# Feed-forward of a mixture-of-experts block: one TensorE semaphore update per chunk, the down projection two chunks back, and one bank for the transposes

**Trace summary.** The page is one execution under the profiler, slowest core; times in us unless marked ns, Lnnn a source line. Parts: engine busy times, 40 slices in busy tenths (PEclk is TensorE's granted clock), DMA queues, the critical chain, the costliest instruction groups (busy, mean ns, idle before and its releaser), DMA issues. The chain is left out here.

```text
span 809.0 us, 33669 instructions
## 1 busy us (share of the span) xinstructions
PE 686.8 (85%) x13562; PEld 559.6 (69%) x13562; DVE 514.7 (64%) x1623; ACT 371.7 (46%) x546; POOL 430.2 (53%) x483
## 2 busy tenths in 40 slices
PE   4489999998989889898998999977999999999100
PEld 2267767766767677676767777766999999999100
DVE  7635666656666475565755667764779676766167
ACT  2133343343434334243343433323767777777048
POOL 8520343644435344354443545436777777777745
PEclk8989999999999999999999999998999999999655
DMA  5884435434445244542445425203433443332197
GB/s 152 217 263 120 120 108 149 133 90 125 139 119 137 72 135 129 130 133 77 136 119 141 127 82 135 63 17 86 126 94 105 149 115 105 107 107 81 53 348 276
DMA packets 84025, 103.56 MB, mean 128 GB/s; under 512 B 15936, under 2 KB 70592, under 8 KB 83872
## 3 DMA queue, kind: packets, MB, share of 16 engines
q1 hardware_dynamic: 75232, 83.57, 36.0%
q0 software_dynamic: 8640, 17.84, 6.8%
HBM read 60.12 MB, written 40.79 MB: 125 GB/s over the span
## 5 line engine op out<-in xcount | busy, mean ns | idle before, releaser
L760 DVE TENSOR_REDUCE neg_max<-score_ps 128x16 f32<-128x1024 f32 x109 | 133.4, 1224 | 144.5 <-PE score_ps L1166 141.8
L281 POOL DMA_INDIRECT slots<-rows_sb,slot_at x128 | 127.1, 993 | 145.3 <-PE o_ps L1219 120.5
L672 ACT ACTIVATE prob<-scoret_ps 128x1024 f32<-128x1024 f32 x112 | 114.6, 1023 | 178.9 <-PE scoret_ps L1166 178.9
L537 POOL DMA_INDIRECT results<-scaled_sb,result_at x142 | 136.2, 959 | 43.1 <-issue 34.5
L1203 PE MATMUL scoret_ps<-max_rows,half 128*64 128x512 bf16 x448 | 68.9, 386 | 27.7 <-DMA max_rows<-maxt_sb 25.6
L1219 PE MATMUL o_ps<-v_sb,prob 128*32 128x18 f32 x7168 | 88.8, 187 | 2.4 <-issue 1.6
L1219 PEld LDWEIGHTS o_ps<-v_sb,prob 128*32 128x32 f32 x7168 | 75.6, 110 | 13.9 <-issue 6.3
L705 ACT CAST w_slot<-wgu_sb 128x1024 fp32r x71 | 74.6, 1051 | 0.4 <-issue 0.3
L1166 PE MATMUL scoret_ps<-blocks,stack 128*64 128x256 f16 x920 | 72.3, 278 | 0.0
L1186 PE MATMUL scoret_ps<-bias_hl,fold 128*64 128x512 f16 x448 | 69.8, 391 | 1.9 <-issue 1.1
L1166 PE MATMUL score_ps<-blocks,stack 128*64 128x256 f16 x872 | 68.4, 278 | 3.0 <-DMA blocks<-scratch 3.0
(11 more groups left out here) (177 smaller groups left out, 1500.3 us busy)
## 6 DMA issues: line engine op xcount, KB each, us to landing
scratch<-qk_hl SPq DMA_DIRECT2D x128, 128.0 KB
stack<-scratch SPq DMA_DIRECT2D x32, 512.0 KB, 4.3
blocks<-scratch SPq DMA_DIRECT2D x128, 128.0 KB, 4.3
xin<-slots SPq DMA_DIRECT2D x71, 130.0 KB
blocks<-results SPq DMA_DIRECT2D x16, 512.0 KB, 6.0
x_sb<-in_x SPq DMA_DIRECT2D x16, 256.0 KB
out<-y_sb SPq DMA_DIRECT2D x16, 256.0 KB, 3.8
results<-scaled_sb,result_at POOLq DMA_INDIRECT x142, 2.4
```

Source lines behind the costliest of these rows:

```text
L281: nc.gpsimd.indirect_dma_start(slots, bass.IndirectOffsetOnAxis(ap=slot_at[:, k % 2, n:n + 1], axis=0), rows_sb[:, k % 2, n // TT, n % TT, ...
L537: pool.indirect_dma_start(results, bass.IndirectOffsetOnAxis(ap=result_at[s % RBUF][:, t:t + 1], axis=0), scaled_sb[:, s % RBUF, t, :], No ...
L672: act.activation(prob[:, (par + u) % 2, :], scoret_ps[:, :, :].rearrange("p b c -> p (b c)"), ACT.Exp).then_inc(exp_done, 1)
L760: dve.tensor_reduce(neg_max[:, par, v, :], ps[:, :, :].rearrange("p b (h k) -> p (b h) k", k=W), AX_X, ALU.max, negate=True).then_inc(max_ ...
```

**Timings so far.**

| | us |
|---|---|
| median time of 3 runs | 809.88 |
| profiled execution, its own time | 810.7 |
| its span | 809.0 |
| PE busy of each 20 us, 660 to 740 | 20.00 |
| DVE busy of 20 us, 680 to 700 | 13.90 |
| ACT busy of 20 us, 680 to 700 | 15.08 |
| POOL busy of 20 us, 680 to 700 | 15.12 |
| first result scatter issued by POOL | 576.37 |
| last PE work in 740 to 760 | about 752 |

**Computes.**

```python
def reference(x, Wq, bq, Wk, bk, Wv, bv, Wo, bo, pos_bias, router_w, w_gate, w_up, w_down):
    # x: (32, 256, 128) f32; attention in windows of 64 tokens, stride 32, 16 heads of 8
    x = layernorm(x + attention(x))
    xt = x.reshape(-1, 128)                              # 8192 tokens
    topk_vals, topk_idx = top_k(xt @ router_w.T, 2)      # 8 experts, 2 for each token
    g = sigmoid(topk_vals)
    g = g / (g.sum(-1, keepdims=True) + 1e-10)
    out = zeros_like(xt)
    for e in range(8):
        ge = sum(where(topk_idx == e, g, 0), -1)
        h = silu(xt @ w_gate[e]) * (xt @ w_up[e])        # 128 -> 256
        out += ge[:, None] * (h @ w_down[e])             # 256 -> 128
    return layernorm(x + out)
```

**Patch.** The four semaphores that TensorE raised in a chunk (gate, up, transposes, y) become one, `chunk_ps`, raised once at the end of each iteration. In iteration s TensorE now does y of chunk s - 2, then gate and up of s, then the transposes of s + 2. Silu, the product and the high part of an iteration all wait for that one update, and so does the scaling of y. The transposes always go to bank 1, also behind chunk 15, and wait for the low part of the chunk before.

```diff
-        def turned_ps(s):
-            return bank[1 if s < 2 * HT * HBUF or s % 2 else 0][:, 0:HALF]
...
                 def weights_in(s, e):
-                    after(act, up_ps, s + 1 - WBUF)
+                    after(act, chunk_ps, s + 1 - WBUF)
...
                 def high(s):
-                    act.wait_ge(xt2_ps, s + 1)
-                    after(act, up_ps, s + 1 - HBUF)
+                    if s < 2:
+                        act.wait_ge(xt2_ps, s + 1)
+                    else:
+                        act.wait_ge(chunk_ps, s - 1)
...
                 def silu(s):
-                    act.wait_ge(gate_ps, s + 1)
+                    act.wait_ge(chunk_ps, s + 1)
...
                 def low(s):
                     dve.wait_ge(x_high, s + 1)
-                    after(dve, up_ps, s + 1 - HBUF)
...
                 def hidden(s):
                     dve.wait_ge(silu_done, s + 1)
-                    dve.wait_ge(up_ps, s + 1)
-
-                    after(dve, y_ps, s + 1 - HBUF)
+                    dve.wait_ge(chunk_ps, s + 1)
...
                 def scale(s):
-                    dve.wait_ge(y_ps, s + 1)
+                    dve.wait_ge(chunk_ps, s + 1 + LATE)
...
                 def turn(s):
-                    if s < 2 * HT * HBUF:
-                        after(pe, x_low, s)
-                    elif s == 2 * HT * HBUF:
-                        pe.wait_ge(chain, LINKS * (STEPS - 1) + 12)
-                    else:
-                        pe.wait_ge(x_low, s - 1)
+                    after(pe, x_low, s)
...
-                e_of = None
-                for s in range(SLOT_CHUNKS):
+                e_of = []
+                for s in range(SLOT_CHUNKS + LATE):
                     if s == FIRST:
                         pe.wait_ge(tables, 2)
-                    e_before, e_of = e_of, table_value(pe, expert_at, s, E - 1)
-                    gate_up(s)
+                    if s < SLOT_CHUNKS:
+                        e_of.append(table_value(pe, expert_at, s, E - 1))
+                    if s >= LATE:
+                        last = down(s - LATE, e_of[s - LATE])
+                    if s < SLOT_CHUNKS:
+                        last = gate_up(s)
...
                     if s + 2 < SLOT_CHUNKS:
-                        turn(s + 2)
-                    if s:
-                        down(s - 1, e_before)
-                down(SLOT_CHUNKS - 1, e_of)
+                        last = turn(s + 2)
+                    last.then_inc(chunk_ps, 1)
```

More of the change, by code:

```diff
@@ L242, in build @@
         fill_made, tables_begun = sem("fill_made"), sem("tables_begun")
-        gate_ps, up_ps, silu_done, h_done = sem("gate_ps"), sem("up_ps"), sem("silu_done"), sem("h_done")
-        y_ps, scaled, result_out = sem("y_ps"), sem("scaled"), [sem(f"result_out{n}") for n in range(RBUF)]
+        chunk_ps, silu_done, h_done = sem("chunk_ps"), sem("silu_done"), sem("h_done")
+        scaled, result_out = sem("scaled"), [sem(f"result_out{n}") for n in range(RBUF)]
         final_in = [sem(f"final_in{n}") for n in range(AHEAD)]
@@ L707, in high @@
                 def high(s):
-                    act.wait_ge(xt2_ps, s + 1)
-                    after(act, up_ps, s + 1 - HBUF)
+                    if s < 2:
+                        act.wait_ge(xt2_ps, s + 1)
+                    else:
+                        act.wait_ge(chunk_ps, s - 1)
                     settle(act)
-                    act.copy(x_hi[:, s % HBUF, :], turned_ps(s)).then_inc(x_high, 1)
+                    act.copy(x_hi[:, s % HBUF, :], bank[1][:, 0:HALF]).then_inc(x_high, 1)
                 def silu(s):
-                    act.wait_ge(gate_ps, s + 1)
+                    act.wait_ge(chunk_ps, s + 1)
                     after(act, h_done, s - 1)
@@ L1007, in low @@
                     dve.wait_ge(x_high, s + 1)
-                    after(dve, up_ps, s + 1 - HBUF)
                     settle(dve)
-                    dve.tensor_tensor(x_lo[:, s % HBUF, :], turned_ps(s), x_hi[:, s % HBUF, :].bitcast(F32),
+                    dve.tensor_tensor(x_lo[:, s % HBUF, :], bank[1][:, 0:HALF], x_hi[:, s % HBUF, :].bitcast(F32),
                                       ALU.subtract).then_inc(x_low, 1)
@@ L1281, in step @@
                         if u == NU and last:
-                            turn(0)
+                            turn(0).then_inc(xt2_ps, 1)
                         if u >= 2:
@@ L1300, in turn @@
                     pe.wait_ge(load_in[s % XBUF], 16 * (s // XBUF + 1))
-                    if s < 2 * HT * HBUF:
-                        after(pe, x_low, s)
-                    elif s == 2 * HT * HBUF:
-                        pe.wait_ge(chain, LINKS * (STEPS - 1) + 12)
-                    else:
-                        pe.wait_ge(x_low, s - 1)
+                    after(pe, x_low, s)
                     for q in range(HT):
-                        last = pe.transpose(turned_ps(s)[:, q * P:(q + 1) * P], xin[:, s % XBUF, q, 0:DM], ident[:, :])
-                    last.then_inc(xt2_ps, 1)
+                        last = pe.transpose(bank[1][:, q * P:(q + 1) * P], xin[:, s % XBUF, q, 0:DM], ident[:, :])
+                    return last
                 def gate_up(s):
@@ L1317, in gate_up @@
                     b, w = s % HBUF, s % WBUF
-                    for n, signal in ((0, gate_ps), (1, up_ps)):
+                    for n in range(2):
                         for hh in range(2):
@@ L1324, in gate_up @@
                             last = pe.matmul(out_ps, w_slot[:, w, 0, cols], x_hi[:, b, :], start=False, stop=True)
-                        last.then_inc(signal, 1)
+                    return last
                 def down(s, e):
@@ L1336, in down @@
                                              start=(c == 0), stop=(c == 1))
-                    last.then_inc(y_ps, 1)
+                    return last
                 for k in range(2):
@@ L1356, in _ @@
                 all_steps(pe, step)
-                turn(1)
+                turn(1).then_inc(xt2_ps, 1)
                 pe.wait_ge(tables, 1)
-                e_of = None
-                for s in range(SLOT_CHUNKS):
+                e_of = []
+                for s in range(SLOT_CHUNKS + LATE):
                     if s == FIRST:
                         pe.wait_ge(tables, 2)
-                    e_before, e_of = e_of, table_value(pe, expert_at, s, E - 1)
-                    gate_up(s)
+                    if s < SLOT_CHUNKS:
[4 more added lines that the diff above has]
+                        last = gate_up(s)
                     if s == 0:
```

**Estimate beforehand.** The prediction took GpSimd's queue of result scatters to set the end, with TensorE full in the feed-forward stage. A start 3 us later gave 809.9 + 3.0 = 812.9 us, range 810.3 to 818 us.

**Outcome.** New time over old: 1.0143, so slower.

The changed kernel takes 820.7 us (median of 10 runs, 811.96 to 824.41) where the kernel before takes 808.9 us (10 runs, 803.64 to 811.36). The ratio is 1.0143, with a 95% interval from 1.0107 to 1.0179: slower. The ratio leaves out the run of 824.41 us, which counts as slow. The profiled execution has a span of 820.1 us.

The account below looks back on a forecast made before the run.

Parts of the forecast that it names:

- TensorE is busy, GpSimd sets the end, and a backlog hides part of TensorE's losses: Feed-forward: TensorE never idles; GpSimd's 142 scatters set the end, only shifts of its queue or TensorE losses above 12 us show.
- Nothing is gained by fewer updates: TensorE's semaphore updates: the change removes updates, not matmuls, and no gap behind an update is seen; a gain of nothing.
- About 3 us are lost at the start: Stage start: late products and TensorE losses delay neg_top by 3 us, and with GpSimd's queue full the end moves 3 us.
- The ring costs 0 to 0.15 us per chunk, mostly hidden: Steady chunks: transposes, silu, product, low part, next transposes take 2.57 against 2.55 us; 0 to 0.15 us per chunk, mostly hidden.
- the opposite risk: Steady chunks: a ring costing 0.25 us per chunk outruns GpSimd's backlog, 818 us; no chance of its own given (slower: 0.56).

**Why the prediction was wrong.**

The forecast was slower, 812.9 us with a range from 810.3 to 818; measured were 820.7 us against 808.9.

**The main cause.** The register load of the expert number came to stand between TensorE's transposes and y, and the transposes' wait for the low part of the chunk before came close in front of it. TensorE's sequencer reads the number only when the low part is there, and y starts 1.03 us behind it in the chunks shown, 1.02 to 1.24 us in others. In the trace the wait's record ends 0.09 us behind the low part, the load starts 0.16 us behind it, and 0.65 us pass from the load to the next instruction. Through the late common update, a low part hangs on the transposes one iteration before. So y delays the transposes behind it, these a low part, and that the y of two chunks later, a ring over two chunks: y to the next transposes 2.43 us (682.82 to 685.25), transposes to the end of the low part 2.12 (682.23 to 684.35), low part to y 1.03 (681.79 to 682.82). The sum is 5.58 us; the two chunks took 5.58 us, where they took 5.09 before. With the load moved ahead of the wait and the rest left as it was, chunks took 2.55 us and the kernel 810.56 us (ratio 1.0025, interval 0.9985 to 1.0065). With the load done twice the last term became 1.68, the sum 6.23, and two chunks took 6.23 us in the median; the kernel took 837.6 us (one run). Of the 11.8 us by which the scatters' span grew, 3.0 were left with the load moved.

**TensorE is busy, GpSimd sets the end, and a backlog hides part of TensorE's losses: right.** VectorE's scaling, which follows TensorE, runs from 573.51 to 752.54 us before and from 573.28 to 772.83 after, 20.5 us longer. GpSimd's last scatter ended only 11.8 us later against its first. From the end of the scaling to the last chunk's first scatter it was 13.1 us before and 3.3 after, which hid 9.8 us of TensorE's loss; from the start of the first scaling to the first scatter it was 2.86 us before and 1.85 after, 1.0 us less. 20.5 - 9.8 + 1.0 = 11.7, and 11.76 with the hundredths. (The forecast put the end of TensorE's work near 752.8 us; its last y ends at 751.7, and 752.54 is the end of the scaling. Nothing hangs on the difference.)

**Nothing is gained by fewer updates: not contradicted.** With the updates for gate, up and y put back into the changed kernel, chunks took 2.55 us, and with the load moved and one update they also took 2.55 us.

**About 3 us are lost at the start: the size right, the path tested only in part.** `neg_top`, on which GpSimd's queue waits behind chunk 4, came so late that `expo` started 3.7 us later against the first scatter. With the load moved ahead it was 2.7 us, with the updates for gate, up and y put back 1.7 us, and these two kernels' scatters took 3.0 and 1.9 us more than before in all. So in those two kernels the start is nearly the whole loss, and about 1 us of the 3.7 belongs to the load, which the forecast did not count. Each of these numbers is from one profiled execution.

**The ring costs 0 to 0.15 us per chunk, mostly hidden: the step that failed.** The prediction closed the ring at the transposes, over one chunk: transposes, silu, product, low part, next transposes, 2.57 us. That sum was too long: from the start of the transposes to the end of the low part it had 2.52 us, and 2.12 were measured (silu began 0.42 us behind the transposes and not 0.58, the product 0.09 us behind silu and not 0.18, the low part 0.59 us behind the start of the product and not 0.74). In the feed-forward's steady part the transposes did not wait for it: the low part ended 0.41 us or more before they started, and this ring cost nothing. What cost the time was left out: the prediction counted only matmuls behind the transposes, and not the register load, which is in no busy row of the profile and stood in the diff. The loss in steady state was 0.24 to 0.35 us per chunk (half of 5.57 to 5.79 us, less 2.55). The forecast had named 0.25 us and 818 us as the opposite risk, but with no term that gives it; that the size came near is luck.

Nor was it mostly hidden. Of the 11.8 us, 3.7 are the start; the other 8.1 fell where GpSimd had no backlog left: 1.5 us in chunks 8 to 14, and 6.6 us from chunk 43 on, near 700 us, where the backlog had been used up and every stall moved the end. With the load moved ahead of the wait these two stretches together lost 0.3 us.

The Trainium skill, page "DMA: Bandwidth & Descriptors", section "Latency and other measured facts", gives a floor of about 600 ns for a `tensor_load`. The trace does not agree for the instruction by itself, which took 0.30 to 0.54 us on TensorE with a median of 0.31; with the two register instructions behind it, it is 0.65 us. The Trainium skill's page "Perfetto Trace Analysis", section "Sequencer Loop", says that control instructions are executed by the sequencer itself, whereas engine instructions are pushed into a queue and wait there. The trace agrees for the load, which ran on the sequencer while the transposes in front of it had not yet started (681.96 against 682.23). But their wait for the low part was not in that queue: it is recorded as an instruction of the sequencer, and the load came behind it.

What stays open: why `neg_top` still comes 1.7 us late with the updates for gate, up and y back, and 2.7 with the load moved. Both keep the new order of y and the update behind the transposes; neither was taken apart further.

**What to carry to other kernels.**

Read the program between a matmul and the one behind it, not only the busy rows: a register load is in none of them and cost 0.65 us here as soon as a wait came close in front of it. The profile has it under its source line, as an instruction of the sequencer. Put such loads ahead of the wait, where the engine still has queued work to cover them. When signals are merged into a later one, go round every ring that passes through the new signal, also those that close over two iterations: here an alternation of a short and a long chunk (2.55 and 3.03 us) was its mark. And keep apart the engine that is full and the one that ends last: GpSimd's backlog hid 9.8 of the 20.5 us that TensorE's side lost, and once it was used up nothing more was hidden.

**What the runs showed of the hardware.**

A load of one register from SBUF on TensorE took 0.30 to 0.54 us, median 0.31 (42 loads); until the sequencer's next instruction, behind the two register instructions that follow it, it was 0.65 us in most chunks. The same load took 0.28 us (median) on ScalarE and 0.27 on SyncE. It did not run ahead of a semaphore wait in front of it: in the changed kernel it started 0.16 us behind the end of the low part in most chunks, and so it was with two loads. It did run ahead of matmuls in front of it that had not started: in the kernel before by 1.15 us against y (682.60 to 683.75). Among the idle times it shows only as "issue" in front of the next matmul:

```profile
PEld o_ps L1325 <- issue: 10.6, 21, 0.8
...
PE o_ps L1325 <- issue: 5.6, 20, 0.5
```

These are rows of the waits of the changed kernel, 640 to 760 us: total, times, longest. They name `o_ps`, every second chunk; `ctx_ps` stands there once, with 0.4 us. With the load moved ahead of the wait the second row is gone, and of the first one time of 0.8 us is left.
